# Mixture-of-experts stages reordered: router with tokens on partitions, VectorE's other work dealt out, normalisation a batch later on GpSimd

### What is the reference?

```python
x = x + 0.5 * L0_ffn(layernorm(x), W)      # stage moe0
x = x + L0_attn(layernorm(x), W)           # stage attn
x = x + 0.5 * L0_ffn(layernorm(x), W)      # stage moe1
x = x + 0.5 * L1_ffn(layernorm(x), W)      # stage tree0
x = x + L1_attn(layernorm(x), W)           # stage mix
x = x + 0.5 * L1_ffn(layernorm(x), W)      # stage tree1

def L0_ffn(x):                             # 8 experts, the best 2 of each token
    scores = softmax(x @ router_w)
    sel = top_k(scores + expert_bias, 2)
    g[n, e] = scores[n, e] if e in sel[n] else 0
    swiglu(x, w1, w2, w3) = (silu(x @ w1) * (x @ w3)) @ w2
    return swiglu(x, sw1, sw2, sw3) + sum_e g[:, e] * swiglu(x, w1[e], w2[e], w3[e])
```

### Which lines change?

The router product takes the tokens as the stationary operand, so that the logits come out with tokens on partitions and 8 columns for each of 4 tiles; ScalarE's copy of the logits and TensorE's four transposes are gone. VectorE's router steps are cut into four parts, and these, the residual add, the statistics and the x_low step stand at other experts than before. The statistics and the normalisation of a batch are done one batch later than before, and the subtraction and scaling that fill `xn` run on GpSimd within the MoE stages. For each routed expert, VectorE first multiplies the up product by the token weights and then by the SiLU output (before: the SiLU output first, then the up product), and the up product of expert j waits for the first of these two multiplications of expert j-2. The first input loads stand in another order, the split of the down weights moves from GpSimd to VectorE, and the steps that prepare the attention stage stand at later experts of moe0's last batch, alternating between two banks. At the end of the attention, the router steps of moe1's first batch stand one or two head pairs earlier, and the normalisation of its last batch is left to moe1.

```diff
+            def normalised(n, b):
+                pool.wait_ge(ln_rstd, n + 1)
+                pool.wait_ge(xn_ps, n)
+                for c in range(TT):
+                    i = nc.gpsimd.tensor_scalar(xn[:, c, :], X[:, b * TT + c, :], mv[:, c, 0:1], rstd[:, c:c + 1], ALU.subtract, ALU.mult)
+                i.then_inc(ln_xn, 1)
...
                         for i in range(NX):
-                            if i == 6 and renorm:
-                                rstd_of(NB * (p + 1) + b - 1)
-                            if first and p == 0 and i == 2:
+                            if b and i == (1 if last else 2):
+                                rstd_of(n0 + b - 2)
+                                normalised(n0 + b - 2, before_of(b - 1))
+                            if last and i == 8:
+                                rstd_of(n0 + b - 1)
+                            if first and p == 0 and i == 1:
                                 rstd_of(2)
+                                normalised(2, 2)
...
-            def router_logits(sM, b, bk=psR):
-                act.wait_ge(sM["lg_ps"], b + 1)
-                copy(lgT[:], bank[:, bk, :]).then_inc(sM["lg_sb"], 1)
...
-                            if i == 8 and renorm:
-                                x_high(n0 + b - 1, before_of(b))
+                            if first and p == 0 and i in (2, 5):
+                                x_high(1 + i // 5, 1 + i // 5)
+                            if b and i == (5 if last else 6):
+                                x_high(n0 + b - 2, before_of(b - 1), psR if last and ahead else psT)
...
-            def normalise(n, b):
-
+            def statistics(n, b):
                 for c in range(TT):
                     i = V.bn_stats(stats[:, c, :], X[:, bass.ds(b * TT + c, 1), :])
                 i.then_inc(ln_stat, 1)
+
+            def normalise(n, b):
+                statistics(n, b)
+                aggregate(n)
+
+            def aggregate(n):
                 wait_apart(dve, ln_stat, n + 1)
+                dve.wait_ge(ln_xn, n)
...
             def router_1(sM, b, bk):
 
-                c = KR * b
-                dve.wait_ge(sM["lgt_ps"], b + 1)
-                V.tensor_copy(rt[:, 0], tok(bk)[:, :, 0:NE]).then_inc(sM["r_chain"], 1)
-                dve.wait_ge(sM["r_chain"], c + 1)
-                V.tensor_reduce(rsum[:, 0, :], rt[:, 0], AX.X, ALU.max).then_inc(sM["r_chain"], 1)
-                dve.wait_ge(sM["r_chain"], c + 2)
-                V.tensor_tensor(rt[:, 1], rt[:, 0], rsum[:, 0, :].unsqueeze(2).to_broadcast([P, TT, NE]), ALU.subtract).then_inc(sM["r_exp_in"], 1)
+                dve.wait_ge(sM["lg_ps"], b + 1)
+                lg = bank[:, bk, 0:TT * NE].rearrange("p (c e) -> p c e", c=TT)
+                V.tensor_reduce(rsum[:, 0, :], lg, AX.X, ALU.max).then_inc(sM["r_chain"], 1)
+                dve.wait_ge(sM["r_chain"], KR * b + 1)
+                V.tensor_tensor(rt[:, 1], lg, rsum[:, 0, :].unsqueeze(2).to_broadcast([P, TT, NE]), ALU.subtract).then_inc(sM["r_exp_in"], 1)
...
+                        chain = n0 + b - 2
                         for i in range(NX):
...
+                                    hi, lo, src = weight_pieces("down", 0)
+                                    V.tensor_tensor(lo, src, hi.bitcast(F32), ALU.subtract).then_inc(w_ready["down"], 1)
...
-                            if i == 5:
-                                tail_add(p, b, renorm)
-                            if i == 7 and renorm:
-                                normalised(n0 + b - 1, before_of(b))
-                            if not last:
-                                if i == r0 + 2:
+                            elif not last:
+                                if i == 0:
                                     router_1(s, b + 1, psR)
-                                if i in (r0 + 3, r0 + 4, r0 + 5):
-                                    router_2(s, b + 1, i - r0 - 3)
+                                if 2 <= i <= 5:
+                                    router_2(s, b + 1, i - 2)
+                            if b:
+                                if i == 0:
+                                    if chain < NB:
+                                        dve.wait_ge(s_x[chain], 16)
+                                    else:
+                                        wait_apart(dve, x_new, chain - NB + 1)
+                                    statistics(chain, before_of(b - 1))
+                                if i == 1:
+                                    aggregate(chain)
+                                if i == (5 if last else 7):
+                                    x_low(chain, before_of(b - 1), psR if last and ahead else psT)
+                                if i == (6 if last else 8):
+                                    tail_add(p, b, False)
+                                if last and i == 7:
+                                    wait_apart(dve, x_new, chain - NB + 2)
+                                    statistics(chain + 1, before_of(b))
+                                if last and i == 8:
+                                    aggregate(chain + 1)
...
                             j = NX * b + i
+                            a = act_s[:, j % 4, :]
+                            g_ps, u_ps = bank[:, GATE_BANKS[j % 3], :], bank[:, 2 + j % 2, :]
+                            dve.wait_ge(s["up_ps"], j + 1)
+                            if i:
+
+                                dve.wait_ge(s_G[(i - 1) // 2], 16 * (NB * (p // 2) + b + 1))
+                                V.tensor_tensor(a, u_ps, gates[i - 1], ALU.mult).then_inc(s["sg"], 1)
+                                dve.wait_ge(s["sg"], NE * b + i)
                             dve.wait_ge(s["silu"], j + 1)
-                            a = act_s[:, j % 4, :]
-                            if i:
-                                dve.wait_ge(s_G[(i - 1) // 2], 16 * (NB * (p // 2) + b + 1))
-                                V.tensor_tensor(a, bank[:, GATE_BANKS[j % 3], :], gates[i - 1], ALU.mult).then_inc(s["sg"], 1)
-                                dve.wait_ge(s["sg"], NE * b + i)
-                            dve.wait_ge(s["up_ps"], j + 1)
                             dve.wait_ge(s["h_lo"], at_least(j - 3))
-                            V.tensor_tensor(h_s[:, j % 4, :], a, bank[:, 2 + j % 2, :], ALU.mult).then_inc(s["h"], 1)
-                            if i == 8 and renorm:
-                                x_low(n0 + b - 1, before_of(b))
...
             def router_mm(sM, b, n, bk=psR):
+
                 pe.wait_ge(x_hi_ready, n)
                 pe.wait_ge(x_lo_ready, n)
                 pe.wait_ge(sM["gT"], b)
-                if sM is S["moe0"] and b == NB - 1:
-                    pe.wait_ge(w_ready["attw"], 2)
-                three(bank[:, bk, :], router_hi[:], router_lo[:], b).then_inc(sM["lg_ps"], 1)
-
-            def router_T(sM, b, bk=psR):
-                pe.wait_ge(sM["lg_sb"], b + 1)
+                hi, lo = router_hi[:, 0:NE], router_lo[:, 0:NE]
                 for c in range(TT):
-                    i = xpose(bank[:, bk, c * P:(c + 1) * P], lgT[:, c * P:(c + 1) * P])
-                i.then_inc(sM["lgt_ps"], 1)
+                    at = slice(b * L + c * P, b * L + (c + 1) * P)
+                    dst = bank[:, bk, c * NE:(c + 1) * NE]
+                    mm(dst, xhi[:, at], hi, start=(c == 0), stop=False)
+                    mm(dst, xhi[:, at], lo, start=False, stop=False)
+                    ins = mm(dst, xlo[:, at], hi, start=False, stop=(c == TT - 1))
+                ins.then_inc(sM["lg_ps"], 1)
...
                 pe.wait_ge(sM["h"], at_least(j - 2))
                 three(bank[:, GATE_BANKS[j % 3], :], up_hi[:, 2 * i, :], up_lo[:, 2 * i, :], b).then_inc(sM["gate_ps"], 1)
-                pe.wait_ge(sM["h"], at_least(j - 1))
+                k = j - 2
+                if k >= 0:
+                    pe.wait_ge(*((sM["h"], k + 1) if k % NX == 0 else (sM["sg"], NE * (k // NX) + k % NX)))
                 three(bank[:, 2 + j % 2, :], up_hi[:, 2 * i + 1, :], up_lo[:, 2 * i + 1, :], b).then_inc(sM["up_ps"], 1)
...
+                            if i == 0 and not last and not (first and p == 0):
+                                router_mm(s, b + 1, NB * p + b + 2)
...
+                            if not last and i == 7:
+                                weights_T(s, b + 1)
+                            if ahead and b == NB - 3:
                                 if i in (1, 3):
-                                    xn_T((i + 1) // 2)
-                            if i == 3:
-                                tail_T(p, b, renorm)
-                            if i == 7 and renorm:
-                                xn_T(n0 + b - 1)
-                            if not last:
-                                if i == r0:
-                                    router_mm(s, b + 1, NB * p + b + 2)
-                                if i == r0 + 1:
-                                    router_T(s, b + 1)
```

(90 more changed lines are left out.)

117 lines of the change are left out of this document (59 added, 58 removed).

### Where does the old version spend its time?

How to read it: one execution, slowest core, us unless ns; L and a number is a source line. 1 busy time by engine, 2 the same in 40 slices (tenths; PEclk the granted TensorE clock), 3 DMA queues, 4 the chain that set the end, 5 groups by cost and what they waited for, 6 DMA issues and landing times. The chain is left out here.

```text
span 757.3 us, 9727 instructions
## 1 busy us (share of the span) xinstructions
PE 624.8 (83%) x3022; PEld 443.9 (59%) x3022; DVE 525.6 (69%) x1102; ACT 419.2 (55%) x651; POOL 340.0 (45%) x269
## 2 busy tenths in 40 slices
PE   4787869898989897776968789889778885789997
PEld 3565647654545454564746566667557664567774
DVE  5867577568595974767576576776737886867774
ACT  4445435566575682545535457667544333467885
POOL 2443436403030000455346558576533432568886
PEclk9789999859696998999899789999999997799999
DMA  7412313664353503230430000000000000000000
GB/s 227 143 23 90 113 47 104 150 155 75 106 104 107 103 2 112 91 112 19 149 104 10 1 0 2 0 1 1 1 1 0 2 1 0 0 1 15 15 15 14
DMA packets 21346, 41.95 MB, mean 55 GB/s; under 512 B 2800, under 2 KB 7536, under 8 KB 19888
## 3 DMA queue, kind: packets, MB, share of 16 engines
q1 hardware_dynamic: 21296, 41.34, 19.3%
HBM read 33.86 MB, written 7.47 MB: 55 GB/s over the span
## 5 line engine op out<-in xcount | busy, mean ns | idle before, releaser
L542 POOL TENSOR_TENSOR QS<-work,KS 128x512 fp32r<-128x512 f32 x128 | 162.9, 1295 | 77.5 <-ACT KS L551 71.6
L551 ACT ACTIVATE KS<-work 128x512 fp32r<-128x512 f32 x200 | 125.3, 627 | 77.9 <-DVE work L1026 40.0
L467 POOL TENSOR_TENSOR QS<-work,KS 128x512 fp32r<-128x512 f32 x72 | 93.8, 1303 | 143.9 <-ACT KS L551 111.6
L1136 DVE SCALAR_TENSOR_TENSOR work<-bank,limit_s,work 128x512 f32<-128x512 f32 x128 | 90.3, 746 | 57.8 <-issue 50.6
L700 ACT ACTIVATE work<-bank 128x1024 f32<-128x1024 f32 x64 | 78.0, 1245 | 35.8 <-PE bank L1361 20.6
L749 ACT ACTIVATE work<-bank,tb_s 128x512 f32<-128x512 f32 x128 | 87.0, 681 | 17.4 <-PE bank L1183 17.3
L433 POOL TENSOR_TENSOR rstd<-veps,mhalf 128x4 f32<-128x4 f32 x24 | 26.5, 1103 | 142.3 <-DVE veps L825 141.6
L1181 PE MATMUL bank<-xhi,up_hi 128*128 128x512 f32 x144 | 67.2, 467 | 12.4 <-DVE work L1026 12.3
L1022 DVE TENSOR_TENSOR work<-bank,tin_s 128x512 f32<-128x512 f32 x64 | 44.0, 687 | 38.6 <-ACT bank L643 31.2
L643 ACT ACTIVATE bank<-bank 128x512 f32<-128x512 f32 x64 | 37.3, 583 | 54.2 <-PE bank L1183 53.7
L1181 PE MATMUL bank<-xhi,tin_s 128*128 128x512 f32 x128 | 64.4, 503 | 0.0
(11 more groups left out here) (146 smaller groups left out, 1334.0 us busy)
## 6 DMA issues: line engine op xcount, KB each, us to landing
tin_s<-g_rows SPq DMA_DIRECT2D x32, 512.0 KB, 5.2
QS<-q_rows SPq DMA_DIRECT2D x16, 192.0 KB
KS<-k_rows SPq DMA_DIRECT2D x16, 192.0 KB
q_rows<-mix_w SPq DMA_DIRECT2D x8, 256.0 KB, 2.6
k_rows<-mix_w SPq DMA_DIRECT2D x8, 256.0 KB, 2.3
QS<-q_rows SPq DMA_DIRECT2D x16, 96.0 KB
KS<-k_rows SPq DMA_DIRECT2D x16, 96.0 KB
X<-in_x SPq DMA_DIRECT2D x4, 256.0 KB, 6.3
```

What stands on the lines that cost most here:

```text
L467: nc.gpsimd.tensor_tensor(node_lo[j % LAG], h_s[:, j % 4, :], node_hi[j % LAG].bitcast(F32), ALU.subtract).then_inc(s["h_lo"], 1)
L542: nc.gpsimd.tensor_tensor(node_lo[i % 4], h_s[:, i % 4, :], node_hi[i % 4].bitcast(F32), ALU.subtract).then_inc(s["h_lo"], 1)
L551: return nc.scalar.activation(dst, src, ACT.Copy, **kw)
L1136: V.scalar_tensor_tensor(h_s[:, (i + c) % 4, :], bank[:, 6 + t % 2, :], limit[:, c:c + 1], act_s[:, (i + c) % 4, :], ALU.is_lt, ALU.mult). ...
```

### What were the times without the change?

| what | before |
|---|---|
| time, median of 3 (lowest to highest) | 752.66 us (748.77 to 756.31) |
| profiled execution, its own time / its span | 759.13 us / 757.3 us |
| TensorE, busy of the span | 624.8 us (83%) |
| VectorE | 525.6 us (69%) |
| ScalarE | 419.2 us (55%) |
| GpSimd | 340.0 us (45%) |
| granted TensorE clock, mean | 0.895 |

### What happened to the run time?

New time over old: 0.948, so faster.

The changed kernel took 712.87 us (median of four, 709.42 to 718.61). The kernel before, measured beside it, took 754.48 us (748.77 to 766.22). The ratio is 0.948, 95% interval 0.938 to 0.958: about 40 us faster. Of most kernels here some executions ran at a lower granted clock and took longer; the ratios leave these out, the medians do not.

A forecast was written before the change was run, and what follows sets the result against it. No engine is full; TensorE's waits leave bubbles of 5.5 to 7.8 us a batch. 21 us from six batches plus 3 us from the handover, less 2 us for clock, gives 22 us: 731 us, range 715 to 747.

The forecast's parts named there:

- What bounds the stages: MoE stages: no engine is full; TensorE waits 1.52 us for VectorE's second product and 4.40 us for the normalised tile.
- The 3.5 us back in each of six batches: MoE batches neither first nor at a stage's edge: 3.5 us shorter bubbles in each of six, 21 us.
- VectorE relieved of 3 us a batch: MoE stages: subtraction and scaling leave VectorE, about 3 us a batch (14 tiles at 810 ns).
- GpSimd has room: MoE stages: four tiles cost GpSimd 1.3 to 4 us; busy 16.50 of 31 us, it has room.
- The fear that the low half of the hidden tile would come late: MoE stages: GpSimd's tiles and VectorE's products slow each other; part of the slower case, some 762 us.
- The bank that comes free earlier: MoE experts: the up bank is freed one product earlier; no separate size given.
- The router and the dealing out: Router steps dealt out so no expert waits for several; logits' transposes and copy dropped; no separate size given.
- 3 us from the handover out of attention: Attention's end into moe1: the last normalisation no longer stands ahead of the experts, 3 us won.
- the way in which the prediction said that it could end slower: GpSimd and VectorE slow each other, attention's first rows come late: 10 us beyond what is won, some 762 us.
- 2 us off for a lower clock: Whole kernel: a fuller TensorE may be granted less clock than 0.92 to 0.94, so 2 us taken off the gain.

### Why was the prediction right in direction and too small?

**The main cause.** In each batch of moe0 and moe1, the two mixture-of-experts stages, TensorE's list asked for the transposes of the normalised tile at expert 7, while the tile's chain was only just under way: statistics on VectorE behind expert 5, the power on GpSimd behind a hidden tile that itself waits for an expert, the subtraction and scaling back on VectorE. TensorE stood for it seven times in the stages, 26.7 us together, and 3.9 us more for the tile of the second input batch. After the change none of these waits is in the stages. The kernel before with the tile and its transposes a batch later (the deferral), and nothing else of the change, had stages of 203.1 us together; they were 241.7 us before and 196.8 us with the whole change. That is 38.6 of the 45.0 us. It took 715.4 us, 0.950 of the time before (0.932 to 0.968); the whole change took 712.9 us, 0.948 (0.938 to 0.958).

The gain is larger than the waits because the clock rose with it. In the two stages TensorE's idle time fell by 35.0 us and its busy time by 10.0 us, at a granted clock of 0.93 and 0.96 instead of 0.90 and 0.91. With the deferral alone the clock was 0.95 and 0.96 and the busy time 11.7 us less; in the two kernels that kept the waits (new order of multiplications alone, tile on GpSimd alone) it was 0.88 to 0.91.

**What bounds the stages.** The prediction said that no engine is full and that the time goes in TensorE's waits for the tile and for VectorE's second product. That held, and the tile was by far the larger: 30.6 us against 12.3 in the two stages.

**The 3.5 us back in each of six batches.** This one term, 21 us, stood for everything inside the stages. The mechanism was right and the term was too small: the stages gave 45.0 us, 5.6 us for each of their eight batches. The deferral of six tiles alone gave 26.0 us in the stages, and the kernel took 731.0 us. Carried through to the last batch of both stages it gave 38.6 us, and the kernel took 715.4 us. So the term was 5 us short for six batches and left the other two out. Part of what the edges gave only moved: behind the ends of the stages the changed kernel's TensorE stood 3.6 and 3.5 us right ahead of the transposes of the last tiles, and from moe1's last second multiplication to the next stage's first SiLU it took 8.6 us instead of 5.0.

**VectorE relieved of 3 us a batch.** The prediction counted this among the gains. It is none: with only the subtraction and scaling moved to GpSimd the two stages of the kernel before became 10.5 us longer (758.2 us in its best execution), and with them given back to VectorE the changed kernel took 714.0 us, the same.

**GpSimd has room.** Right: four parts cost it 3.1 to 3.4 us in the timelines, within the 1.3 to 4 us given. The fear that the low half of the hidden tile would come late showed as a new wait of TensorE, 5.5 us in moe1 and 3.1 us in moe0. With the tile back on VectorE it was 0.9 us in moe1.

**The bank that comes free earlier.** No gain is shown for it: with the new order of the multiplications alone the ratio was 1.000 (0.9945 to 1.0055). VectorE's wait of 22.0 us for the SiLU output in moe1 turned into one of 18.1 us for TensorE. With the old order put back in the changed kernel the stages were no longer than with the new one (193.3 against 196.8 us), but the kernel took 721.8 us, at a lower clock in the attention; whether the order has a part in that is open.

**The router and the dealing out.** Not run apart. In moe1 TensorE's waits for VectorE's second product fell from 8.2 to 2.6 us and those for the token weights from 3.6 us to none, and with the deferral alone they had stayed (6.8 and 3.6 us). But new waits for GpSimd's half of the hidden tile and for ScalarE (7.5 us) took that up: moe1 was 94.5 us long with the whole change and 94.0 us with the deferral alone. In moe0 the whole change has 6.9 us more than the deferral alone, and 3.8 us of them are the second input batch's tile. TensorE's part of the router is no cheaper: the 12 narrow matmuls run from 330.75 to 332.08 us, 1.33 us; the old form had three products of 512 columns, which start 0.23 us apart at full clock, and four transposes.

**3 us from the handover out of attention.** About right in size. From the last exponential to moe1's first second product it took 22.2 us before and 18.5 us after. In all three kernels with the changed edge it was 18.4 to 18.5 us, in all five with the old one 22.2 to 23.5 us. Whether the normalisation that no longer stands there gave it, or the router steps that stand earlier, was not run apart. The total does not show it, as the start of the attention took back more: the first exponential came 12.8 us behind moe0's last second product instead of 4.4 us. The first scores stood 5.04 us, and in the kernel they wait for the loads of their rows, the last of which was issued at 130.34 us. That is the last part of the way in which the prediction said that it could end slower, and it came true with 8.4 us. The exponentials in between took 4.1 us less, at a clock of 0.84 against 0.81, and with that the attention as a whole kept its length; no run shows that these 4.1 us come from the change.

**2 us off for a lower clock.** The sign was wrong: the clock rose in both stages. The trace of the kernel before shows one drop. TensorE stood idle for 4.40 us up to 360.61 us; its granted clock was 1.00 until 359, 0.57 in the next microsecond and 0.50 (1.2 of 2.4 GHz) in each of the five that followed, and its matmuls of 512 columns took 0.63 us instead of 0.39. So in these stages it was the idle TensorE and not the full one that got less clock. In the attention, where TensorE was 90% busy, the clock was 0.82, and no run shows why.

**The sum.** 731 us was forecast and 712.9 us measured, 40 us gained for 22; the median lies 2 us under the range's lower end of 715. Of the terms, 21 us for the stages was mis-sized, as they gave 45.0; the 3 us for the handover were there, 3.7 us; the 2 us off for the clock had the wrong sign; and the later start of the attention, 8.4 us, was named as a danger but not in the sum.

### What carries over to other kernels?

When an engine that runs its list in order waits for the end of a chain over several others, move the place where it asks, not the engine that does the work: here that alone gave 0.950, while moving the work alone gave nothing. Count such waits once for every time they occur, and add what the lower clock behind each of them costs. Look behind the end of the stage as well, since the last wait may only have moved there. A wait put down to one engine may only change its name when that engine is taken out of it, so look at whether the stage got shorter.

### What did the runs show of the hardware?

The granted clock in the attention ran from 0.75 to 0.89 over these kernels, and the stage's length went with it: 177.4 us at 0.75 (the changed kernel with the old order of multiplications), 162.4 at 0.83 (the changed kernel), 158.0 at 0.88 (the deferral alone) and 153.0 at 0.89 (the new order of multiplications alone). The last of these has the same attention code as the kernel before, which had 161.8 us at 0.82. So the profiles of two kernels can differ by 9 us in a stage that was not changed, and the stage that was changed has to be read by itself.

GpSimd's work slows VectorE's on this tile. With GpSimd idle behind its power, in the attention at 287.31 us of the kernel before, VectorE made the four parts in 1.11 us; in moe1, with GpSimd in two of its subtractions, they took 3.01 us. The longest single part in moe1 took 1298 ns, as long as one of GpSimd's subtractions there (1297 ns on the mean), and the median part 334 ns. The Trainium skill, "SBUF — State Buffer", section "SBUF: two separate sides", says that the two engines share a port pair that is an exclusive lock: a VectorE instruction that needs both of its ports and a GpSimd instruction exclude each other, and the one that comes second waits for the whole of the first. The durations agree with that. The Trainium skill, "GPSIMD Engine Reference", section "4.1 Engine selection", calls one-input operations roughly line-rate on GpSimd. Here one part took GpSimd 797 ns in the median and VectorE 334 to 343 ns, so for this size the measurement is against it.
